# A transformer layer on one core: second feed-forward layer interleaved with the last two attention chunks

**Trace summary.** One profiled execution on the slowest core, in us unless ns is written; L12 is line 12 of the kernel. 1 busy time (PEld: TensorE's weight loads), 2 busy tenths in 40 slices (PEclk: granted clock), 3 DMA queues, 4 the chain that ended last, 5 costly groups with the idle time before them and its releaser, 6 DMA issues.

```text
span 504.6 us, 12378 instructions
## 1 busy us (share of the span) xinstructions
PE 457.1 (91%) x3989; PEld 320.9 (64%) x3989; DVE 429.7 (85%) x1173; ACT 297.4 (59%) x626; POOL 136.9 (27%) x183
## 2 busy tenths in 40 slices
PE   1789999999999798999999999959799999999996
PEld 0445555666666576779888898836356666666664
DVE  3589999999999963799999999754899999999996
ACT  3645555555556486687877878514555555555553
POOL 2206499900000244354645445341000000000000
PEclk9999999999999989999999999987999999999999
DMA  6101320000000000000000000000000000000002
GB/s 214 32 1 33 106 69 2 1 0 0 0 0 2 1 1 1 1 2 1 0 0 0 0 0 0 2 0 1 2 0 2 0 0 0 0 0 0 0 0 83
DMA packets 6701, 7.04 MB, mean 14 GB/s; under 512 B 818, under 2 KB 5170, under 8 KB 6676
## 3 DMA queue, kind: packets, MB, share of 16 engines
q1 hardware_dynamic: 6532, 6.33, 4.1%
q10 hardware_dynamic: 144, 0.39, 0.2%
HBM read 5.67 MB, written 1.05 MB: 13 GB/s over the span
## 4 chain that ended last, share of the span: by engine, by line
PE 69%; DVE 14%; ACT 7%; issue 6%; POOL 2%; DMA 1%; DVEq 0%; ACTq 0%; POOLq 0%
PE bank L1151 14%; PE bank L1165 9%; PE bank L1163 9%; PE bank L1164 9%; DVE h L808 5%; ACT gate_s L321 3%; PE bank L1205 3%; DVE h_lo L814 3%; PE bank L1344 3%; PE bank L1307 3%; PE bank L1356 2%; DVE x L797 2%; PE bank L1265 1%; PE bank L1313 1%; PE bank L1319 1%
## 5 line engine op out<-in xcount | busy, mean ns | idle before, releaser
L326 ACT ACTIVATE h_hi<-h 128x512 f16<-128x512 f32 x144 | 90.7, 630 | 131.2 <-DVE h L808 131.2
L808 DVE SCALAR_TENSOR_TENSOR h<-bank,gate_s 128x512 f32<-128x512 f32 x144 | 99.4, 690 | 26.2 <-ACT gate_s L321 18.7
L1151 PE MATMUL bank<-w_hi,h_hi 128*128 (+1 forms) x576 | 105.1, 220 | 14.1 <-DVE h_lo L814 9.4
L1163 PE MATMUL bank<-xt_hi,w_hi 128*128 128x512 f16 x288 | 110.3, 383 | 1.2 <-DVE h L808 1.2
L1164 PE MATMUL bank<-xt_hi,w_lo 128*128 128x512 f16 x288 | 110.2, 383 | 0.0
L1165 PE MATMUL bank<-xt_lo,w_hi 128*128 128x512 f16 x288 | 110.2, 383 | 0.0
L1151 PE MATMUL bank<-w_hi,h_lo 128*128 (+1 forms) x576 | 104.7, 219 | 0.0
L1151 PE MATMUL bank<-w_lo,h_hi 128*128 (+1 forms) x576 | 104.7, 219 | 0.0
L814 DVE TENSOR_TENSOR h_lo<-h,h_hi 128x512 f16<-128x512 f32 x144 | 102.2, 710 | 0.1
L797 DVE SCALAR_TENSOR_TENSOR x<-bank,wts,x 128x128 f32<-128x128 f32 x288 | 86.4, 342 | 1.0 <-PE bank L1151 0.9
L321 ACT ACTIVATE gate_s<-bank 128x512 f32<-128x512 f32 x144 | 83.5, 580 | 0.0
(11 more groups left out here) (164 smaller groups left out, 814.1 us busy)
## 6 DMA issues: line engine op xcount, KB each, us to landing
wf<-in_w_ffn SPq DMA_DIRECT2D x8, 384.0 KB, 3.3
x<-in_x SPq DMA_DIRECT2D x4, 256.0 KB, 4.6
out_dram<-x SPq DMA_DIRECT2D x4, 256.0 KB, 2.3
cst<-in_consts SPq DMA_DIRECT2D x1, 455.0 KB, 5.0
wf<-in_w_ffn ACTq DMA_DIRECT2D x1, 384.0 KB, 3.8
wqkvg<-in_w_qkvg SPq DMA_DIRECT2D x1, 256.0 KB
wslots<-in_w_slots SPq DMA_DIRECT2D x3, 64.0 KB
wo<-in_w_out SPq DMA_DIRECT2D x1, 64.0 KB
```

Of the source, the lines that this page charges most:

```text
L326: act.activation(h_hi[:, g, ih, :], h32[:, ih, :], ACT.Copy).then_inc(hhi_done, 1)
L808: nc.vector.scalar_tensor_tensor(h32[:, ih, :], up_ps[ih][:, :], HS / (XS * WS), gate_s[:, ih, :], ALU.mult, ALU.mult).then_inc(hmul_done, 1)
L1151: i = mm(dst, hp[:, g, ih, c * P:(c + 1) * P], wcols(wp, e, at, D), start=(k == 0), stop=(k == 3 * IH - 1))
L1163: mm(ps[:, :], wcols(w_hi, e, at, P), xt_hi[:, ts], start=True, stop=False)
```

**Starting point.**

| what | value |
|---|---|
| runs | 504.86, 505.26, 506.14 us |
| profiled execution | 506.52 us, of which the span from the first to the last instruction 504.6 us |
| mean granted PE clock | 0.985 of 2.4 GHz |
| busy share of the span: PE, DVE, ACT, POOL | 91%, 85%, 59%, 27% |
| chain that ended last: PE, DVE, ACT, issue, POOL | 69%, 14%, 7%, 6%, 2% |

**Task.**

```
x = x + 0.5 * ffn(layernorm(x))
x = x + attention(layernorm(x))
x = x + 0.5 * ffn(layernorm(x))
```

**Change tried.** The change writes the drained attention steps 17 and 18 and the start of the second feed-forward layer as one list per engine:

- `moments(2, 0)` and the root of group 0 stand ahead of step 16 (`before()`); the moments of groups 1 to 3 are spread between chunk 14's and chunk 15's last operations.
- PE turns groups 0 and 1, and makes the units of the shared expert for group 0, between the last products of chunks 14 and 15. Group 2 and the shared expert's further units follow at once; group 3 is turned behind two units of group 2. The router's products come after that, all four groups together, and the shared expert's last units behind them.
- All products of zeros from step 16 on are taken out.
- POOL instead of DVE makes the eight low halves of the shared expert's product, and the last two steps of the routing (`route_weigh`, `route_weights`).
- The routing steps on DVE move back: the two best and their places stand before the loop over the experts, the next four steps in the first routed expert.
- ACT loads its function tables three times from here (Silu, Sigmoid, Silu) instead of twice.
- The turned values of all groups share one bank; the router's products go to another bank than before.

The core of the diff (lines that only rename or reindent are left out):

```diff
-        xt_ps = [bank[6:8], bank[6:8], bank[2:4]]
-        router_ps = bank[5][:, 0:NC * ER]
+        xt_ps = [bank[6:8], bank[6:8], [bank[6], bank[6]]]
+        router_ps = [bank[5][:, 0:NC * ER], bank[7][:, 0:NC * ER]]
...
 @block.scalar
-            attention(act, attn_step, before)
+            attention(act, attn_step)
+            act.preload_act_table(ACT.Silu)
+            apply(2, 0)
+            copy_o(*out14)
+            high(2, 0)
+            o_square(*fifteen)
             apply(2, 1)
-            high(2, 0)
+            half(1, 0, 0, True, 0)
+            copy_o(*out15)
+            high(2, 1)
+            half(1, 0, 0, True, 1)
             apply(2, 2)
-            high(2, 1)
+            half(1, 0, 1, True, 0)
+            high(2, 2)
+            half(1, 0, 1, True, 1)
             apply(2, 3)
-            high(2, 2)
+            half(1, 0, 2, True, 0)
+            half(1, 0, 2, True, 1)
             high(2, 3)
+            act.preload_act_table(ACT.Sigmoid)
             scores(1)
+            half(1, 0, 3, True, 0)
+            half(1, 0, 3, True, 1)
             ffn(1)
...
 @block.gpsimd
+            def rest_of(u, g, ih):
+                pool.wait_ge(hhi_done, u + 1)
+                nc.gpsimd.tensor_tensor(h_lo[:, g, ih, :], h32[:, ih, :], h_hi[:, g, ih, :],
+                                        ALU.subtract).then_inc(hlo_done, 1)
...
             attention(pool, attn_step, before)
-            tokens(2, 2, NG)
+            root_o(*out14)
+            gate_o(*fifteen)
+            tokens(2, 1, 2)
...
+            rest_of(IH * SPF, 0, 0)
+            tokens(2, 3, NG)
+            for u in range(1, IH * NG):
+                rest_of(IH * SPF + u, u // IH, u % IH)
+            route_weigh(1)
+            route_weights(1)
...
 @block.vector
+            norm_shares(*fifteen)
+            centre(2, 1)
+            norm_squares(*out15)
+            norm_variance(*out15)
+            moments(2, 2)
+            norm_apply(*out15)
+            hidden(1, first, 0, False)
+            add_y(*out15)
             moments(2, 3)
+            low_part(2, 1)
             centre(2, 2)
...
+            low_part(2, 3)
             route_z(1)
+            add_half(1, 0, 1, 0)
+            hidden(1, first + 6, 0, False)
+            route_best(1)
+            add_half(1, 0, 1, 1)
+            hidden(1, first + 7, 1, False)
+            route_which(1)
             ffn(1)
...
                 if f:
-                    with dve.Fori(1, E) as e:
+                    step(f, 1, 0, 0, (route_sum, route_inverse), False)
+                    step(f, 1, 1, 0, (route_share, route_pick))
+                    routed(f, 8)
+                    for g in range(2, NG):
+                        step(f, 1, g, 0)
+                    with dve.Fori(2, E) as e:
...
 @block.tensor
             attention(pe, attn_step)
-            keep_busy(vturn_ps, 8)
+            turn_p(*fifteen)
+            weights_a(*fifteen)
             turn(2, 0)
-            keep_busy(vturn_ps, 4)
+            turn_o(*out14)
+            out_proj(*out14)
+            outputs(*fifteen)
             turn(2, 1)
-            keep_busy(vturn_ps, 4)
-            router(1, 0)
+            unit(1, 0, 0, 0, False)
+            turn_o(*out15)
+            unit(1, 0, 0, 1, False)
+            out_proj(*out15)
+            unit(1, 0, 1, 0, False)
             turn(2, 2)
+            unit(1, 0, 1, 1, False)
+            down_half(1, 0, 0, 0)
+            unit(1, 0, 2, 0, False)
+            down_half(1, 0, 0, 1)
+            unit(1, 0, 2, 1, False)
+            down_half(1, 0, 1, 0)
             turn(2, 3)
-            keep_busy(vturn_ps, 4)
+            for g in range(NG):
+                router(1, g)
+            unit(1, 0, 3, 0, False)
+            down_half(1, 0, 1, 1)
+            unit(1, 0, 3, 1, False)
+            down_half(1, 0, 2, 0)
             ffn(1)
```

More of the change, by code:

```diff
@@ L313, in step, with half @@
             def step(f, e, g, first):
-                s = SPF * f + NG * e + g
                 for ih in range(IH):
+                    half(f, e, g, first, ih)
+            def half(f, e, g, first, ih):
+                    s = SPF * f + NG * e + g
                     u = IH * s + ih
@@ L333, in ffn @@
             def ffn(f):
[L334 to L337, removed]
+                if f == 0:
+                    for g in range(NG):
+                        step(f, 0, g, True)
+                        if g == 1:
+                            split_expert(1)
                 if f:
@@ L815, in rest_of, with step @@
                                         ALU.subtract).then_inc(hlo_done, 1)
-            def step(f, e, g, e2, extras=(None, None)):
+            def step(f, e, g, e2, extras=(None, None), own_rest=True):
                 for ih in range(IH):
@@ L824, in step @@
                     hidden(f, u, ih, f == 0 and e2 is None and g == 0)
-                    if not (e2 is None and g == 0 and ih == 0):
+                    if not (e2 is None and g == 0 and ih == 0) and (own_rest or ih):
                         rest_of(u - 1, (g - (ih == 0)) % NG, 1 - ih)
@@ L1059, in attn_step, with before @@
                     mask_s(*front)
[L1061 to L1065, removed]
+            def before():
+                moments(2, 0)
             moments(0, 0)
@@ L1090, in _ @@
             attention(dve, attn_step, before)
+            fifteen, out14, out15 = stages(NC + 1, NC + 1)[2], stages(NC + 1, NC + 1)[3], stages(NC + 2, NC + 2)[3]
+            norm_squares(*out14)
+            prob_total(*fifteen)
+            prob_scale(*fifteen)
+            norm_variance(*out14)
+            prob_invert(*fifteen)
+            centre(2, 0)
+            norm_apply(*out14)
+            mask_a(*fifteen)
+            moments(2, 1)
+            add_y(*out14)
+            low_part(2, 0)
+            norm_shares(*fifteen)
[4 more added lines that the diff above has]
+            norm_apply(*out15)
+            first = IH * SPF
+            hidden(1, first, 0, False)
+            add_y(*out15)
             moments(2, 3)
+            low_part(2, 1)
             centre(2, 2)
-            low_part(2, 0)
+            hidden(1, first + 1, 1, False)
+            hidden(1, first + 2, 0, False)
+            low_part(2, 2)
+            hidden(1, first + 3, 1, False)
             centre(2, 3)
-            low_part(2, 1)
-            low_part(2, 2)
+            for j in range(2):
+                add_half(1, 0, 0, j)
+                hidden(1, first + 4 + j, j, False)
             low_part(2, 3)
             route_z(1)
+            add_half(1, 0, 1, 0)
[4 more added lines that the diff above has]
+            route_which(1)
             ffn(1)
@@ L1161, in unit @@
                 ts = slice(g * GW, (g + 1) * GW)
+                if f == 1 and isinstance(e, int) and e == 0:
+                    pe.wait_ge(xt_lo_done, NG * 2 + g + 1)
                 for at, ps, done in ((ih * P, gate_ps[ih], gate_done), (I + ih * P, up_ps[ih], up_done)):
@@ L1168, in ffn @@
                 pe.wait_ge(wlo0_done, 1)
-                if f:
-                    pe.wait_ge(S["y_added"], NC)
-                for g in range(NG):
+                for g in range(NG if f == 0 else 0):
                     unit(f, 0, g, 0, g == 0)
@@ L1478, in attention @@
         step(2 * k + 1, 5)
-    for i in range(NC, NC + 3):
-        if before:
-            before(i)
-        step(i, i)
+    if before:
+        before()
+    step(NC, NC)
 def kernel(**inputs):
```

86 lines of the change are left out of this document (41 added, 45 removed).

**Effect.** New time over old: 0.9936, so faster.

The changed kernel takes 502.75 us (median of 6 runs, 501.69 to 503.08) against 505.70 of the kernel before in the same session (504.86 to 506.88): a ratio of 0.9936, 95% interval 0.9922 to 0.9950. That is faster by 0.64%, more than the 0.3% that can be told from no change. The profiled execution took 503.0 us with a span of 501.2.

What follows compares the result with a forecast made beforehand. The prediction took a chain of hand-overs to bound the seam, and PE, with DVE close behind, the expert loop. 506.52 - 5.25 = 501.3, plus 2.6 for the clock gives 503.9, or 502.6 from the median; forecast 503.4, range 500.6 to 506.4.

Steps and rivals of the forecast that it cites:

- The end is the second routed expert plus a constant: From the second layer's second routed expert on nothing changes: its start plus 119.77 us is the time.
- Step 16 and chunk 15: Group 0's moments cost 0.3 us; without four products of zeros (0.65 us), chunk 15's product with the values ends at 333.1.
- The hole: Ahead of group 1's turn PE has nothing from 333.0 to 336.4: a hole of 3.4 us stays.
- The clock: Behind the hole units 0 and 1 run at 1.2 GHz: 2.6 us more.
- rival 2: Gain mostly given back: another clock fall in later waits (1.3 to 2.6 us) or `shift` waiting 2.3; 505.3 us, chance 0.21.
- Unit 2 and the router released by `low_part`: Unit 2 waits for group 1's `low_part`, to 343.0; the router waits 2.8 us for `high` and `low_part`.
- Units 4 to 7 at 2.4 GHz: In the shared expert, units 4 to 7 run with 0.215 us between matmuls, against 0.43 for units 0 and 1.
- Rival 3: PE stays at 1.2 GHz for the whole shared expert; sign: units 4 and 5 at 0.43 us a matmul; 508.7 us, chance 0.14.
- The first routed expert: DVE brings the routing into it, waiting 1.6 us for POOL's weights: 20.3 us long, leaving 5.25 of 8.5 us gained.
- POOL's low halves for nothing: In the shared expert, POOL's low halves take 1.16 us each against 0.59 on DVE, and no product waits.
- The table loads: Of ACT's three loads, the first lies under group 1's hole, the second in the 2.8 us wait; the third counts, 1.28.
- Two inputs at once: During POOL's eight low halves, two DVE `shift` operations with both inputs in main buffer could wait 2.3 us; taken as 0.

Runs made afterwards that it cites:

- e6: The changed kernel with POOL also making the first routed expert's low halves (all but the last) and DVE the last two routing steps: 502.35 us, ratio 0.9923.
- e8: The changed kernel with e2's order, e5, e6, group 1's halves ahead of unit 0's silu and product, and zeros at five places: 494.92 us, ratio 0.9772.
- e1: The changed kernel with products of zeros put back at seven places where PE waits from step 17 on: 500.78 us, ratio 0.9891.
- e9: e8 with the routing's small steps half a step earlier in the first routed expert: 493.52 us, ratio 0.9753.
- e10: The changed kernel with products of zeros only ahead of chunk 15's product with the values (3, 5 and 2): 500.84 us, ratio 0.9900.
- e2: The changed kernel with group 1's root ahead of chunk 15's gate on POOL: 501.21 us, ratio 0.9907.
- e7: The kernel before without its 27 products of zeros in steps 16 and 17: 506.22 us, ratio 1.0003.
- e5: The changed kernel with group 3's centring, turn, halves and the router earlier: 500.32 us, ratio 0.9883.
- e3: The changed kernel with the shared expert's eight low halves back on DVE, each behind the next unit's product: 504.24 us, ratio 0.9960.
- e4: The changed kernel with the last two routing steps on DVE instead of POOL, in the same place: 502.71 us, ratio 0.9925.

**Why the prediction was right, step by step.**

The forecast was 503.4 us in a range of 500.6 to 506.4, and 502.75 was measured. The path and the waits were those forecast, but for a fall of the clock ahead of the hole. That the number came out so near is in part luck. The chain was 1.3 us late at chunk 15's product (334.41 for 333.1), and the terms behind it, with the 2.6 us for the clock, were forecast too long: 12.5 us from there to unit 2 took 11.9, 17.5 from there to the end of unit 6's product took 16.4, and 21.0 from there to the second routed expert took 20.5.

- *The end is the second routed expert plus a constant*: 119.77 us before and 119.81 in the change, and through the runs up to 0.6 us more, most in e6 and e8.
- *Step 16 and chunk 15*: the probabilities were done at 327.87 (forecast 327.8). The product with the values ended at 334.41, not 333.1. **This is the term that was wrong.** The prediction took the four products of zeros for an obstacle and counted 0.65 us of gain. The zeros at these places also held the clock: it fell at 329.3, chunk 15's weights took 1.97 us and not 1.16, and the gain turned into a loss. Counted from the turn of chunk 14's probabilities the forecast was 12.3 us, the kernel before has 12.6; the four traces with zeros there (e1, e8, e9, e10) have 12.3, the six without (the change, e2 to e6) 13.4 to 14.9. In the kernel before, the 0.65 us would have been worth nothing, since DVE was still at the moments (e7); after the change DVE does wait for this product, 0.37 us.
- *The hole*: 3.34 us, forecast 3.4, behind the gate and the root on POOL; e2 shows that this order makes 1.84 of it.
- *The clock*: 2.6 us were forecast, for one fall, at units 0 and 1. That fall came, as the second of four, and cost 2.0 up to unit 2. The first, at 329.3, is in no rival; it cost 1.1. The third and fourth are the mechanism of rival 2 and cost 0 and 0.25: unit 4's wait of 0.7 and group 2's turn's of 1.5 went down for the third. The router's wait was 1.56 and not 2.8 with or without these falls (it is 1.56 in e10 as well). That e1's 2.3 us lies so near to 2.6 is a coincidence of these terms and of e1's own late zeros.
- *Unit 2 and the router released by `low_part`*: both seen. *Units 4 to 7 at 2.4 GHz*: 4 and 5 were; the end of 6 and the start of 7 were not. Rival 3's sign, units 4 and 5 at 0.43 us, did not appear.
- *The first routed expert*: it began at 364.83 (forecast 361.2 + 2.6 = 363.8) and took 18.36 us, at the lower edge of the 18 to 21 named. DVE carried the routing into it as forecast: its places were done at 367.2 (365.2 + 2.6 = 367.8), the wait for POOL's weights was 1.43 (1.6), and the second expert came at 383.19 (384.1). PE's lateness at the start was DVE's to swallow. That this queue sets the end is shown by e5, and by e1, where PE began the first routed expert 4.2 us earlier and the second followed only 2.8 earlier, as unit 6's product did (2.6).
- *POOL's low halves for nothing*: 1.16 us each, and no down half waited for POOL after the change. In the first routed expert, which has no such slack, the same low halves do hold PE up (e6).
- *The table loads*: the first of the three did not lie under the hole in front of group 1 but at 328.19 to 329.47, where it held group 0's centring up by 0.1 us; PE did not wait for that.
- *Two inputs at once*: the prediction found no such meeting in the change, and no `shift` met a low half of POOL. e6 made one and e9 took it away: 1.13 against 0.29. The Trainium skill, page "SBUF — State Buffer", section "Who interferes with whom", says that such a DVE instruction and a GpSimd instruction that reads the buffer exclude each other for the whole of it; these rows agree. Other rows of the change's trace show the same in attention, and one that differs at the seam:

```profile
243.97 0.83 POOL L654 TENSOR_TENSOR qk_parts<-qk,qk_parts 128x256 f16<-128x256 f32 x1
244.19 0.76 DVE L1052 SCALAR_TENSOR_TENSOR o<-o,o_rstd 128x128 f32<-128x128 f32 x1
...
345.94 1.04 POOL L547 TENSOR_TENSOR rstd<-var_e,power 128x4 f32<-128x4 f32 x1
346.03 0.15 DVE L757 SCALAR_TENSOR_TENSOR shift<-mv,rstd 128x4 f32<-128x4 f32 x1
```

The first DVE instruction takes 0.29 elsewhere (338.82 us) and here ends 0.15 behind POOL's. The `shift`, with two inputs as well, is through long before POOL's root, whose operands have 4 columns. So the rule did not hold for the length of every GpSimd instruction, and the measured row counts.

**What to carry to other kernels.**

Work that is pulled forward is worth what arrives at the point where the streams meet: find the queue that sets that point (here DVE behind unit 6's product) and ask which of the moves shortens the way to it. Products of zeros that seem to stand in the way may be holding the clock for the chain behind them, so take them out one place at a time and look at the granted clock ahead of the wait, not only behind it. Where GpSimd takes over work from VectorE, look for VectorE's instructions whose inputs lie in the main buffer, those with two above all, and keep them out of the time in which GpSimd's long ones run.

**What was not expected of the hardware.**

- The clock fell at 329.3 us with no hole ahead of it: PE's longest wait since 320 us had been the 0.84 us just before, and it was busy for 1.94 of the 2.70 us from 326.0 to 328.7. It fell between 327.5 and 330.7 in all seven traces without the zeros at these places (the change, e2 to e6, and e7, which is the kernel before without them), and in none of the five with them (the kernel before, e1, e8, e9, e10).
- Which falls follow is not fixed by the order of the instructions. The change, e4 and e6 have the same up to unit 6's product. The change has four low stretches there; e6 has one of 13.6 us, and none behind it at the same waits of 2.37 and 1.56 us:

```profile
327.60:341.10 13.50, 9.16 (x36) 7.38 (x37) 7.03 (x34) 4.06 (x9) 4.97 (x7) 0.50 0.00 0
341.20:382.02 40.82, 32.94 (x307) 19.88 (x306) 26.79 (x115) 22.78 (x42) 17.68 (x17) 1.00 0.01 1
```

  Behind the wait of 2.37 us ahead of unit 2 the clock fell in the traces of the change, e3, e4 and e5, and not in those of e2, e6 and e10. What decides it stays open.
